# GpSimd splits each weight package in eight slices instead of two

### What does this kernel compute?

```python
x = x + _L0_ffn_ref(_L0_cond_ref(x, cond_512, ...), gate_w, bias, Wg, Wu, Wd, Sg, Su, Sd)
x = x + _L1_ffn_ref(_L1_cond_ref(x, cond_512, ...), W_base, b_base, W_gate, A, B)

def _L0_ffn_ref(hidden_states, gate_w, bias, Wg, Wu, Wd, Sg, Su, Sd):      # x: 2048 x 512
    scores = jax.nn.sigmoid(x @ gate_w.T) + bias
    topk_w, topk_idx = jax.lax.top_k(scores, TOPK)                          # 4 of 16
    ...
    g = jnp.einsum('th,eih->eti', x, Wg)                                    # I = 256, H = 512
    u = jnp.einsum('th,eih->eti', x, Wu)
    zw = jax.nn.silu(g) * u * cw.T[:, :, None]
    out = jnp.einsum('eti,ehi->th', zw, Wd)
    out = out + jax.nn.silu(x @ Sg.T) * (x @ Su.T) @ Sd.T
```

### What does the change do?

The casts and the subtractions of a package go over eight slices of 388 columns instead of two of 1,552. So GpSimd issues 16 instructions for a package instead of 4. The order stays: all casts, then all subtractions. s_pk still rises twice for a package, behind the fourth and the eighth subtraction, so who waits for it waits for the same counts; the semaphore between cast and subtraction now counts eight to a package.

```diff
-            HALVES = (slice(0, PACK // 2), slice(PACK // 2, PACK))
+            PIECES = 8
+            SLICES = [slice(k * PACK // PIECES, (k + 1) * PACK // PIECES) for k in range(PIECES)]
...
                 hold(pool, s_raw[RAW[m]], 16 * (RAW[:m].count(RAW[m]) + 1))
-                for k, cols in enumerate(HALVES):
+                for k, cols in enumerate(SLICES):
                     pool.tensor_copy(pack[:, place(m), 0, cols], raws[RAW[m]][:, cols]).then_inc(s_pk_hi, 1)
-                for k, cols in enumerate(HALVES):
-                    pool.wait_ge(s_pk_hi, 2 * m + k + 1)
-                    pool.tensor_tensor(pack[:, place(m), 1, cols], raws[RAW[m]][:, cols],
-                                       pack[:, place(m), 0, cols].bitcast(F), SUB).then_inc(s_pk, 1)
+                for k, cols in enumerate(SLICES):
+                    pool.wait_ge(s_pk_hi, PIECES * m + k + 1)
+                    ins = pool.tensor_tensor(pack[:, place(m), 1, cols], raws[RAW[m]][:, cols],
+                                             pack[:, place(m), 0, cols].bitcast(F), SUB)
+                    if (k + 1) % (PIECES // 2) == 0:
+                        ins.then_inc(s_pk, 1)
                 pool.wait_ge(s_pk, 2 * m + 2)
```

### Where does the old version spend its time?

How to read it: one execution, slowest core, us unless ns; L and a number is a source line. 1 busy time by engine, 2 the same in 40 slices (tenths; PEclk the granted TensorE clock), 3 DMA queues, 4 the chain that set the end, 5 groups by cost and what they waited for, 6 DMA issues and landing times.

```text
span 1095.0 us, 16843 instructions
## 1 busy us (share of the span) xinstructions
PE 974.0 (89%) x4926; PEld 807.4 (74%) x4927; DVE 487.8 (45%) x1295; ACT 386.2 (35%) x830; POOL 409.4 (37%) x328
## 2 busy tenths in 40 slices
PE   5488998988998899999889999999588887789998
PEld 5477887877776677777677777777487766668886
DVE  4766445544355343232223233232288535454455
ACT  1233444332332333333323433333345313324331
POOL 5543243335372330346696800000337624400011
PEclk9989999997999999999989999999898888889999
DMA  6424244335774435447566333333447635521121
GB/s 155 167 98 165 91 170 154 135 125 205 249 261 142 152 98 164 162 113 271 168 197 215 99 112 105 106 108 122 147 146 246 214 125 173 192 77 58 59 78 57
DMA packets 67099, 160.96 MB, mean 147 GB/s; under 512 B 12720, under 2 KB 12720, under 8 KB 64432
## 3 DMA queue, kind: packets, MB, share of 16 engines
q1 hardware_dynamic: 37840, 64.69, 20.6%
q0 software_dynamic: 15392, 70.56, 18.4%
q10 hardware_dynamic: 13824, 25.17, 6.0%
HBM read 100.55 MB, written 59.83 MB: 146 GB/s over the span
## 4 chain that ended last, share of the span: by engine, by line
PE 71%; DVE 13%; DMA 7%; issue 3%; ACT 3%; POOL 2%; SPq 1%; ACTq 0%; POOLq 0%; DVEq 0%
PE bank L635 53%; PE bank L645 4%; PE bank L1074 4%; DVE csum L1611 4%; DMA x_rows<-csum 3%; PE bank L1092 2%; DMA xrow<-x_rows 2%; DVE composite L576 2%; PE bank L748 2%; PE bank L653 1%; POOL pack L1768 1%; PE bank L983 1%; PE bank L699 1%; ACT composite L529 1%; DVE A L576 1%
## 5 line engine op out<-in xcount | busy, mean ns | idle before, releaser
L635 PE MATMUL bank<-pack,xT 128*128 (+1 forms) x1344 | 368.6, 415 | 15.8 <-DVE yo L1683 7.2
L635 PEld LDWEIGHTS bank<-pack,xT 128*128 128x128 f32 x1344 | 245.0, 194 | 63.0 <-issue 9.2
L635 PE MATMUL bank<-xin,composite 128*128 128x512 f32 x864 | 215.8, 407 | 13.2 <-DVE composite L576 13.2
L635 PEld LDWEIGHTS bank<-xin,composite 128*128 128x128 f32 x864 | 166.7, 195 | 53.1 <-DVE composite L576 15.2
L635 PE MATMUL bank<-pack,zT 128*128 (+1 forms) x576 | 152.3, 400 | 10.0 <-DVE zT L1556 9.8
L1551 DVE TENSOR_TENSOR xT<-bank,xT 128x512 fp32r<-128x512 f32 x96 | 66.3, 692 | 193.3 <-ACT xT L872 193.2
L635 PEld LDWEIGHTS bank<-pack,zT 128*128 128x128 f32 x576 | 106.1, 189 | 41.6 <-DVE zT L1556 10.5
L645 PE MATMUL bank<-A,back_taps 128*128 128x224 f32 (+2 forms) x720 | 107.4, 309 | 27.0 <-DVE A L576 17.6
L645 PEld LDWEIGHTS bank<-A,back_taps 128*128 128x128 f32 x720 | 100.8, 203 | 30.5 <-DVE A L576 15.4
L1800 POOL DMA_INDIRECT sorted_x<-prow,slot x64 | 62.5, 976 | 111.8 <-DVE slot L1409 94.2
L563 ACT ACTIVATE crow<-bank,beta,scl 128x506 f32<-128x506 f32 x32 | 24.8, 776 | 214.3 <-PE bank L635 155.3
(11 more groups left out here) (288 smaller groups left out, 1135.5 us busy)
## 6 DMA issues: line engine op xcount, KB each, us to landing
tin<-sorted_x SPq DMA_DIRECT2D x80, 256.0 KB, 3.1
tile_y<-ty ACTq DMA_DIRECT2D x80, 256.0 KB, 3.5
rawp<-in_packs POOLq DMA_DIRECT2D x13, 1552.0 KB, 7.7
raw<-in_packs POOLq DMA_DIRECT2D x5, 1552.0 KB, 7.6
xrow<-in_x SPq DMA_DIRECT2D x16, 256.0 KB, 2.7
token_x<-crow SPq DMA_DIRECT2D x16, 256.0 KB, 2.0
prow<-token_x POOLq DMA_DIRECT2D x16, 256.0 KB, 3.1
tin<-token_x SPq DMA_DIRECT2D x16, 256.0 KB, 3.2
```

The costliest lines, as they stand in the source:

```text
L635: mm = pe.matmul(dst, lhs(p), rhs(q), start=start and k == 0, stop=stop and k == n - 1)
```

### How fast was the old version?

| | |
|---|---|
| median of 3 runs | 1097.5 us (1095.6 to 1097.51) |
| the profiled execution | 1096.82 us, span 1095.0 us |
| TensorE busy | 974.0 us (89%) |
| VectorE busy | 487.8 us (45%) |
| GpSimd busy | 409.4 us (37%), 328 instructions |
| mean granted TensorE clock | 0.956 |
| one package on GpSimd | two casts of 1,552 columns 2.90 us, two subtractions 7.03 us |
| chain that ended last | PE 71%, DVE 13%, DMA 7%, POOL 2% |

### What happened to the run time?

Run time stayed within half a per cent, up by 0.39%.

The kernel became slower: 1102.1 us median (1097.0 to 1104.3, 13 runs) against 1096.9 us (1093.4 to 1099.8, 13 runs), ratio 1.0039 with a 95% interval of 1.0026 to 1.0051, so 4.3 us more (the medians lie 5.2 us apart). The profiled execution has a span of 1100.3 us against 1095.0.

What follows compares the result with a forecast made beforehand. It took the length of GpSimd's instructions to matter twice, by blocking VectorE and by a fixed part per piece that TensorE waits for late: 1097.5 - 9.2 + 4.2 = 1092.5 us, range 1088 to 1103.5 us.

Steps and rivals of the forecast that it cites:

- -9.2 us from VectorE: Set-up and routing table: VectorE's held two-SBUF-input instructions get in at closer GpSimd boundaries, 9.2 us less in all.
- +4.2 us from GpSimd's longer splitting: Two late packages at 529 to 550 us: twelve more instructions of 0.17 us cost 2.1 us each, 4.2 us more.
- The step that failed: Beside GpSimd's packages: with a boundary every 0.5 to 1.0 us the two long VectorE instructions get in too.
- Package 0, before 50 us: Set-up: the two A corrections, 5.35 us beside two subtractions, get in sooner, returning about 4.5 us before 50 us.
- The xin correction: Set-up: xin, 7.64 us against a median of 0.68, gets in sooner, 1.2 us more (TensorE's wait at 90 us: 1.45).
- cmp_t: Routing table chain: cmp_t, which took 6.04 us, gets in at a GpSimd boundary, 3.5 us less.
- its strongest rival: Long VectorE instructions never get in: xin returns the early gain, cmp_t held 2.1 us longer; about 1103.5 us; slower 0.36.

### Why was the prediction wrong?

The change made the kernel 0.39% slower (0.26 to 0.51%), 1102.1 us, where 1092.5 us had been forecast. The forecast was -9.2 us from VectorE and +4.2 us from GpSimd's longer splitting. The second term came true; the first was missing as a whole: where it should have been complete, at TensorE's first product behind the routing table, TensorE stood 0.1 us behind the kernel before.

**The main cause of the loss** is the fixed part of GpSimd's instructions on two packages among the expert tiles. Sixteen instructions for a package instead of four take 11.5 us instead of 9.9. From 529 us on two packages are split one behind the other while TensorE runs out of work, and its wait for them went from 5.7 to 9.5 us; behind it TensorE stood 3.8 us later. With packages 4 to 17 alone in eighths the kernel took 1100.0 us against 1096.6 (ratio 1.0031, interval 1.0011 to 1.0051; a first, shorter timing gave the same median and left the ratio undecided). With another cure in place (below) the kernel took 1083.5 us with the late packages in halves and 1088.3 with them in eighths (ratios to before of 0.9887 and 0.9924, with intervals that overlap). This term had been predicted as 4.2 us, from 12 instructions of 0.17 us: 2.1 us for a package. The slices cost 1.6 us for each of the two packages, and about 0.6 us came from the later start of the second. The mechanism and nearly the size were right.

**The step that failed** is the gain on VectorE: that with a GpSimd boundary every 0.5 to 1.0 us, VectorE's instructions with two SBUF inputs would get in everywhere, the two long ones too, which the kernel before had shown to pass one boundary unserved. There are three places.

- Package 0, before 50 us. Predicted -4.5 us, measured -6.1 us: the two A corrections (VectorE makes the low parts of the convolution kernels) took 1.26 us instead of 5.35, and TensorE's next product started at 43.5 us instead of 49.6. This step held. How much there is to gain varies: in one other trace with package 0 in halves that product started at 45.5 us.
- The xin correction (the low part of the convolution's input) beside package 2. It was to end soon and keep the early gain, with 1.2 us more. Instead it was held past thirteen boundaries and took 11.0 us instead of 7.6, since the package it waited out had become longer. TensorE's place fell back from 6.1 to 2.0 us ahead. TensorE, which had now stood idle for 4.85 us instead of 1.45, also went on at a granted clock of 0.50 (88.3 to 92 us; the level of 1.2 GHz) where the kernel before had 1.00 (2.4 GHz), so its next 27 instructions took 6.32 us instead of 3.86; at the product after them it was 1.0 us ahead (94.8 against 95.7 us).
- cmp_t (a product of 1,280 values on one partition) beside package 3, on which the routing table and TensorE wait. Predicted -3.5 us; it took 7.7 us instead of 6.1, and at 338 us TensorE stood 0.1 us behind. With packages 0 to 3 alone in eighths the kernel took 1097.5 us, the same as before (ratio 1.0008, interval 0.9984 to 1.0033).

The prediction named this outcome as its strongest rival, at 1103.5 us (its terms add up to 1103.8), but for the wrong reason. It took the length of the VectorE instruction for what decides, since the two long ones had passed a boundary unserved and the short ones had not. With xin cut into pieces of 128 columns the first piece was still held for 11.4 us and the kernel took 1102.9 us. What the held instructions have in common is their place: GpSimd's package there starts right behind a DMA issue of its own (package 5's load at 74.9 us, the padding scatters ahead of package 3). Packages 0 and 1, where VectorE gets in at the next boundary, start after GpSimd has waited.

That starting straight on from the DMA issue is what shuts VectorE out was shown in two ways. With the load alone moved behind package 2, xin took 0.8 us and TensorE went on at 83.3 us instead of 88.3, while cmp_t, still behind the scatters, took 7.7 us; the kernel took 1094.2 us. With one memset of one column, waited for, between the DMA issues and the packages 2 and 3, xin took 0.7 us and cmp_t 2.1, and the one execution took 1088.2 us; xin asked during the pause behind the memset, cmp_t in the midst of the queued subtractions, so it is cmp_t that shows the later boundaries to be open. There the load of package 5 was issued as before and was under way beside package 2, and in the changed kernel xin was held until 87 us although the load's traffic had ended by 83 us: the transfer is not what keeps VectorE out. Waiting after each of the 32 instructions of both packages gave the same, 1088.3 us.

So the forecast's gain on VectorE was to be had, and more: with these waits and the late packages in halves the kernel took 1083.5 us against 1096.6, about 12 us less by the ratio (0.9887, interval 0.9854 to 0.9921), where the forecast had 9.2. The wait of TensorE at the routing table fell from 4.7 us to 0.4, and the product behind it took 1.65 us instead of 2.93, at a granted clock of 1.00 instead of 0.51; the forecast had no term for the clock.

Why a DMA issue ahead keeps VectorE out is argued, not shown. The Trainium skill, SBUF — State Buffer, section "Who interferes with whom", calls the port pair that both engines share an exclusive lock, and says that a VectorE instruction with two SBUF inputs contends with a GpSimd instruction that reads SBUF. The traces agree: VectorE's tile work, which reads PSUM, kept its 692 ns beside the splitting, and one subtraction was lengthened from 3.54 to 3.98 us when xin got in ahead of it. The Trainium skill, GPSIMD Engine Reference, section "2.1 Instruction dispatch", says that a core of GpSimd starts on the next instruction as soon as it has finished its own share of the last, and section "4. When to use GPSIMD" that two of the cores make the descriptors of a DMA. If those two lag behind the others after an issue, some core is always inside an instruction and no boundary is common to all; a wait for an instruction's end brings them together. No run here looks at single cores.

One case does not fit a plain rule: with only package 0 in eighths, xin got in beside package 2 although the load's issue stood ahead of it, at the boundary between two casts of 1,552 columns and the subtractions (the kernel took 1091.8 us, 0.9931 of before). With eight casts, the same boundary gave it nothing. In that trace GpSimd paused for 0.10 us between the issue and the first cast, where it went straight on in all six traces with xin held. Whether such a short pause does what a wait does, or a long instruction lets the cores come together again, stays open.

The span after is 5.3 us longer where TensorE was 3.8 us later at 554 us. The rest arose between 785 and 877 us, where neither kernel splits a package. This stretch varies by itself: TensorE's longest wait there, for ends_u, was 1.3 us in the profile before and 6.2 after, but also 5.4 and 1.9 in two traces of one and the same kernel (late packages alone in eighths). The rest is therefore not put down to the change.

### What carries over to other kernels?

Smaller slices on GpSimd let a waiting VectorE instruction in only where a boundary between them serves it; behind a DMA issue of GpSimd's own none did, and then the slices only made the stall longer. Put a wait for a tiny instruction's end, or no DMA issue, ahead of such a run, and look in the trace at one VectorE instruction per place before a gain at one place is carried over to the others. Slice only the work that stands beside such VectorE instructions: here package 0 to 3, and not the late ones, whose length TensorE waits for.

### What did the runs show of the hardware?

- A VectorE tensor_tensor of 128 columns from SBUF was kept out for 11.4 us, over some fifteen boundaries between GpSimd instructions of 388 columns that followed straight on a DMA issue. With one GpSimd memset of 0.12 us, waited for, behind the DMA issues, cmp_t, which asked in the midst of the queued subtractions, took 2.1 us instead of 7.7.
- The fixed part of a GpSimd instruction, in a row of its like: casts went from 2.90 to 3.69 us for six instructions more (0.13 us each), subtractions from 7.03 to 7.86 us for six more (0.14 us each), less than the 0.17 us read from instructions that stood alone.
- TensorE's first six products took 2.92 us behind a wait of 5.7 us (granted clock 0.50, 550.3 to 553.2 us of the kernel before) and 1.66 us behind one of 1.67 us (1.00, 541.0 to 542.7 us of the kernel after); behind the table 2.93 us after a wait of 6.27 us (0.50) and 1.65 us after 0.44 us with the drained boundaries (1.00).
